# Mixer tokens in the order of the chunks: a straight write by VectorE, and mixer_in's weights read with a stride of 64 numbers

## The diff under test

The axes of `mixer_tokens` are swapped. VectorE's operation of normalisation A then reads and writes its 448 numbers in order, and each weight load of mixer_in takes 49 numbers that lie 64 numbers (256 bytes) apart. Nothing else is different; the numbers of instructions and waits stay as they were.

```diff
-            ln = sb("mixer_tokens", [128, NJ, NA], at=part)
+            ln = sb("mixer_tokens", [128, NA, NJ], at=part)
...
                         for b in range(2):
-                            ins = mm(bank_of["h", n][64 * b:64 * b + NA, r * MH:(r + 1) * MH], ln[:, s + r, :],
+                            ins = mm(bank_of["h", n][64 * b:64 * b + NA, r * MH:(r + 1) * MH], ln[:, :, s + r],
                                      wa1[:, b, :])
...
-                        ins = nc.vector.scalar_tensor_tensor(ln[:, :, CA * n:CA * n + CA],
-                                                             src.rearrange("p (a j) -> p j a", j=NJ), c("padone"),
-                                                             r.rearrange("p (a j) -> p j a", j=NJ),
-                                                             ALU.add, ALU.mult)
+                        ins = nc.vector.scalar_tensor_tensor(ln[:, CA * n:CA * n + CA, :].rearrange("p a j -> p (a j)"),
+                                                             src, c("padone"), r, ALU.add, ALU.mult)
```

## What the kernel has to compute

```python
t = _to_tokens(x)                       # 32 x 3136 x 48
t = t + _L1_attn_ref(_ln_t(t), ...)     # the mixer, below
t = t + _L1_ffn_ref(_ln_t(t), ...)
...
def _L1_attn_ref(x, w1, ...):
    h = jnp.einsum('bnc,hc->bnh', x, w1)                 # mixer_in: 48 -> 96
    h = jax.nn.relu(_bn(h, ...))
    X = jnp.fft.fft(h, axis=1, norm='ortho')             # over the 3136 tokens
    ...                                                  # gates
    y = jnp.fft.ifft(xr + 1j * xi, axis=1, norm='ortho').real
    o = jnp.einsum('bnh,ch->bnc', y, w2)
    return _bn(o, ...)
```

## Where the time went without the edit

| | before |
|---|---|
| time, median of 3 (lowest to highest) | 3071.22 us (3069.41 to 3079.95) |
| profiled execution, its own time / its span | 3082.14 / 3080.2 us |
| PE (TensorE matmul) busy | 2695.5 us, 88% |
| PEld (TensorE weight load) busy | 1872.1 us, 61% |
| DVE (VectorE) busy | 1940.2 us, 63% |
| ACT (ScalarE) busy | 2004.8 us, 65% |
| PE's share of the chain that ended last | 39% |
| granted TensorE clock, mean | 0.985 |

### One profiled run, no edit

The page is one execution under the profiler, slowest core; times in us unless marked ns, Lnnn a source line. Parts: engine busy times, 40 slices in busy tenths (PEclk is TensorE's granted clock), DMA queues, the critical chain, the costliest instruction groups (busy, mean ns, idle before and its releaser), DMA issues.

```text
span 3080.2 us, 133553 instructions
## 1 busy us (share of the span) xinstructions
PE 2695.5 (88%) x56874; PEld 1872.1 (61%) x56874; DVE 1940.2 (63%) x3440; ACT 2004.8 (65%) x4241; POOL 487.5 (16%) x624
## 2 busy tenths in 40 slices
PE   0089999999999788999999999999999999999986
PEld 0077777777777545665755756646657557466463
DVE  4578888888888724546556456465465564654655
ACT  0077777777777646657667577576576675775764
POOL 4022222222222200011011010010110110100102
PEclk9999999999999999999999999999999999999998
DMA  9822222222222110011010010010110100100001
GB/s 160 155 63 65 64 64 64 65 64 64 64 65 64 44 28 17 9 27 32 3 33 19 16 33 13 23 33 6 30 30 6 34 17 18 33 13 23 22 7 29
DMA packets 146423, 124.80 MB, mean 41 GB/s; under 512 B 106064, under 2 KB 139856, under 8 KB 144336
## 3 DMA queue, kind: packets, MB, share of 16 engines
q1 hardware_dynamic: 137648, 97.95, 14.8%
q0 software_dynamic: 8192, 19.28, 1.9%
q10 hardware_dynamic: 288, 3.24, 0.3%
HBM read 81.86 MB, written 38.54 MB: 39 GB/s over the span
## 4 chain that ended last, share of the span: by engine, by line
PE 39%; ACT 16%; DVE 6%; issue 4%; DVEq 0%; ACTq 0%; POOLq 0%; POOL 0%
PE bank L1003 39%; ACT var_rstd L876 3%; ACT gate_t L895 2%; ACT gate_u L899 2%; ACT gate_t L897 2%; ACT squares L868 2%; ACT gate_u L906 1%; ACT ffn_y L924 1%; DVE ffn_y L1267 1%; ACT mixer_out L916 1%; DVE ffn_hidden L1270 1%; DVE gate_t L1228 1%; ACT mixer_in L975 1%; ACT var_rstd L879 1%; DVE gate_u L1231 1%
## 5 line engine op out<-in xcount | busy, mean ns | idle before, releaser
L843 POOL TENSOR_TENSOR out_chunk<-tokens_tail,ffn_o 128x448 f32<-128x448 f32 x112 | 117.8, 1052 | 1766.8 <-DVE ffn_o L1275 1766.8
L653 DVE TENSOR_REDUCE max<-bank 113x16 f32<-113x784 f32 x256 | 248.3, 970 | 65.1 <-PE bank L567 65.1
L656 DVE TENSOR_TENSOR shifted<-bank,max 113x784 f32<-113x784 f32 x256 | 250.0, 976 | 32.8 <-DVE max L653 0.2
L1003 PE MATMUL bank<-xmid_chunk,weights 64*128 64x448 f32 (+1 forms) x672 | 230.8, 602 | 43.0 <-ACT ffn_o L929 17.3
L1003 PEld LDWEIGHTS bank<-forward_twiddles,dft 128*96 128x96 f32 x1600 | 198.9, 168 | 107.0 <-issue 58.1
L489 ACT ACTIVATE probsT<-bank 113x392 f32<-113x392 f32 x512 | 228.3, 506 | 54.4 <-PE bank L583 54.4
L1226 DVE SCALAR_TENSOR_TENSOR gate_u<-bank,minus_rd,gate_t 96x256 f32<-96x256 f32 (+1 forms) x208 | 97.6, 469 | 253.5 <-ACT gate_u L899 248.0
L1003 PE MATMUL bank<-forward_twiddles,dft 128*96 128x128 f32 x1600 | 220.9, 282 | 22.6 <-DVE gate_t L1228 13.6
L567 PE MATMUL bank<-k,q 64*49 64x98 f32 x8192 | 202.6, 247 | 27.1 <-issue 26.3
L868 ACT ACTIVATE squares<-bank 128x448 f32<-128x448 f32 x224 | 121.4, 542 | 158.6 <-PE bank L1003 158.6
L567 PEld LDWEIGHTS bank<-k,q 64*49 64x49 f32 x8192 | 180.0, 121 | 68.3 <-issue 68.3
(11 more groups left out here) (127 smaller groups left out, 5821.4 us busy)
## 6 DMA issues: line engine op xcount, KB each, us to landing
x_stats_in<-x_dram SPq DMA_DIRECT2D x32, 588.0 KB, 25.4
x_group<-x_dram SPq DMA_DIRECT2D x256, 73.5 KB, 2.6
x_residual<-x_dram SPq DMA_DIRECT2D x256, 73.5 KB, 1.9
x_mid<-x_mid_group POOLq DMA_DIRECT2D x256, 73.5 KB, 2.1
xmid_chunk<-x_mid SPq DMA_DIRECT2D x224, 84.0 KB, 2.1
out_dram<-out_chunk SPq DMA_DIRECT2D x224, 84.0 KB, 1.9
forward_twiddles<-twiddles_dram ACTq DMA_DIRECT2D x1, 1600.0 KB, 6.7
inverse_twiddles<-twiddles_dram ACTq DMA_DIRECT2D x1, 1568.0 KB, 10.7
```

The source lines that it names most:

```text
L653: nc.vector.tensor_reduce(top, src, AX.X, ALU.max).then_inc(mxs.sem, 1)
L656: nc.vector.tensor_tensor(p[PROW, b, :, :, :, 0:WT].rearrange("p r w s t -> p r (w s) t"), src, top.unsqueeze(3).to_broadcast([64 + WT, 2, ...
L843: nc.gpsimd.tensor_tensor(ob[:, k % 2, :], xb[:, tok], o16[:, k % 2, :], ALU.add)\
L1003: return nc.tensor.matmul(dst, lhs, rhs, start=start, stop=stop)
```

## Expected

TensorE was taken to set the pace where the change acts. Strided loads add 23 us and VectorE's shorter write saves 5 us, so 3071 + 18 = 3089 us, range 3060 to 3145.

## On the chip

The edit cost 1.7% of the run time.

The changed kernel takes 3133.91 us (median of 4 runs, 3129.48 to 3136.75), the kernel before 3075.59 us (median of 4, the three of the table and one beside the changed kernel): 58 us more. The ratio is put at 1.0174, with a 95% interval of 1.0146 to 1.0202, which is 45 to 62 us; the quotient of the two medians, 1.0190, lies within it. The prediction was 3089 us, in a range of 3060 to 3145.

A forecast was written before the change was run, and what follows sets the result against it.

The forecast's parts named there:

- the bound for the costliest load: mixer_in: VectorE's extra 0.69 ns per lone number added to every weight, 60 ns a load, 74 us over 4096 loads.
- What VectorE gains: Last layer normalisation: only the last write before mixer_in counts, 989 to 680 ns, 0.31 us a round, 5 us over 16.
- That mixer_in is on the path, so that a load longer than the stream costs time in every round: mixer_in: 256 TensorE matmuls in 10.77 us, 42.1 ns each, every round; a load beyond the streamed columns adds time.
- The size of the strided load: mixer_in's weight loads: estimated at 47.7 ns, 5.6 ns over today, 23 us in all.
- a doubled cost per weight: mixer_in's weight loads: the estimate chosen between the bounds, 47.7 ns a load, 23 us in all.
- a hidden cost: mixer_in: a load of 49 weights needs about 26 ns, covered until a number costs 1.7 times as much.
- the prediction's own split: TensorE weight loads: 0.44 ns per number and 4.7 ns besides, from loads of 64 and 48 numbers.
- One number in 16 bytes: SBUF wants at least two hits per 16-byte line for full bandwidth; the stride gives one; not shown for TensorE's weights.
- The way to the other side: mixer_in: strided load stays under the streamed columns' 42 ns, only the 5 us gain remains, 3066 us; no separate chance given.

## Review

### Why the prediction was right in its direction, and where its sum was too small

The kernel became slower, 3133.91 against 3075.59 us, ratio 1.0174 (1.0146 to 1.0202), because each weight load of mixer_in (the 256 matmuls of a round that take the tokens as weights) reads 49 numbers that lie 256 bytes apart. A load lasts 219 ns in the profile, not 124, and no longer hides behind the 96 columns that are streamed past it. Loads overlap, so the pace is their spacing: 57.6 ns from one to the next, not 42.1. mixer_in, on the path in every round, takes 14.74 us and not 10.77. With the straight write kept and 49 numbers side by side read as weights (not the ones that the mixer needs), loads took 124 ns, mixer_in 10.77 us, and the kernel 3063.67 us, not to be told from the kernel before beside it (3069.79 us; ratio 0.9992, 0.9964 to 1.0019). The forecast was 18 us more, and 58 were measured: the sign was right, and the time lay in the range because the range went up to the bound for the costliest load, 74 us.

- **What VectorE gains.** The prediction took its write from 989 to 680 ns, and said that only the last write before mixer_in is on the path, which gives 0.31 us a round, 5 us in all. It held. The write takes 684 ns, and in every round but the first the way from the last squares of the normalisation to mixer_in shrank from 4.49 or 4.50 us to 4.20 or 4.21. VectorE is busy 32 us less, and most of that is worth nothing.
- **That mixer_in is on the path, so that a load longer than the stream costs time in every round.** It held. With 48 columns streamed and not 96, and the weights 256 bytes apart, mixer_in took 14.62 us: the load sets the pace, 14.74 / 256 = 57.6 ns a matmul. The stage behind it kept its length, so each microsecond lost in mixer_in was lost at the end.
- **The size of the strided load: the term that was mis-sized.** The prediction took a doubled cost per weight, 47.7 ns a load and 23 us in all, between a hidden cost (26 ns a load, under the 42.1 of the stream) and a bound of 60 ns a load and 74 us. Measured were 57.6 ns and about 63 us in 16 rounds. By the prediction's own split (4.7 ns a load and the rest per number) that is (57.6 - 4.7) / 49 = 1.08 ns a number, 2.5 times the 0.44 of weights side by side. This split is an estimate: it takes its two rows for ones with more weights than columns, but the row of 48 weights streams 49 columns, and no run shows a load of 49 numbers side by side with nothing to hide it. The bound came nearer, within 2.4 ns, but by luck as far as these runs go: it adds what VectorE pays for a strided number, and none of them ties that to a weight load.
- **Why it was more than double.** Two costs add up. With pitches of 65 and 68 numbers, and with every fourth number, loads took 178 to 179 ns and mixer_in 11.96 to 11.99 us, 46.7 to 46.8 ns a matmul: the doubled cost of the prediction, to 1 ns. That is partly luck, as no row gave the factor of two. The change's pitch of 64 numbers alone had 219 ns and 14.74 us. Of the 3.97 us a round, 1.2 come with any step of 16 bytes or more that was tried, and 2.8 with the 256 bytes on top. The second part was not foreseen at all, and it is the larger. That 64 is worse than 65 and 68 is shown; why is open, as is whether other steps, such as 32, 128 or 512 bytes, cost the same: none was run.
- **One number in 16 bytes.** The Trainium skill, "SBUF — State Buffer", Specifications (TRN2), says that SBUF gives its full bandwidth from two hits in a 16-byte line on. The runs agree: every second number, two in 16 bytes, loads in 125 ns, as side by side; every fourth, one in 16 bytes, in 179. At 256, 260 and 272 bytes alike one number falls in 16 bytes, and yet the loads took 219, 179 and 178 ns.
- **The way to the other side.** It had the strided load hidden under the 42 ns of the stream, and 3066 us. Even the cheapest step tried with one number in 16 bytes came out above those 42 ns, at 46.7; only the step of two numbers stayed hidden.

### What to carry to other kernels

When a layout is turned, look at both sides of the tile: here VectorE paid for the turned order once per chunk (988 against 684 ns, mostly off the path), and TensorE paid for strided weights in each of the 256 loads of a round, on the path. The weight loads cost nothing as long as the columns streamed past them took longer; here the room was 42.1 ns against an estimated 26, and a step of 256 bytes needed 57.6. If a strided weight can't be avoided, try two numbers within 16 bytes (no loss here), or at least a pitch other than 64 numbers: one unused number per row took mixer_in from 14.74 to 11.96 us here.

### What the runs showed that was not expected

- A load of 49 weights (four bytes each) took 124 ns side by side, 125 with a step of 2 numbers, 179 with 4, 178 to 179 with 65 and 68, and 219 with 64. Steps of 16, 260 and 272 bytes cost the same, and 256 bytes cost more than any of them.
- Matmuls with 48 and with 96 columns behind a strided load have nearly the same spacing (14.62 and 14.74 us for 256) and the same median duration, 277 ns: here the duration of a matmul in the profile does not tell how many columns it streams.
